# Two-layer gated attention with mixture of experts: preparation pieces rescheduled over the causal stage, two-round inverse roots, key blocks moved by DMA

## The edit

- Each preparation Q2 to Q5 starts at a fixed step (8, 21, 35, 49) and has one piece a step: its stats, std and norm no longer stand in the same steps as the previous preparation's split, copies and turn. The router's pieces stand two steps apart. Q1's pieces are gathered into seven steps, so that its DMA transposes are issued at step 5 instead of step 8. GpSimd's clearing of the value blocks and its band mask move to later, separate steps.
- The inverse root has two rounds (three operations and four) in place of three rounds of three; the seed's argument is scaled by 64/9.
- For the local layer the key blocks `kz` are copied from `kT` by four DMA transfers instead of four VectorE copies for each preparation.
- For the first preparation ScalarE takes the squares that GpSimd took, and the shifted logits are written a few pieces later.

```diff
@@ -32,6 +32,7 @@
 MAGIC = float(0x5F3759DF)
+ROOT = 64.0 / 9.0
@@ -47,6 +48,7 @@
 LAG = 2
+CLEARED, BANDED = (12, 17, 19, 23), 25
@@ -62,7 +64,7 @@
 Q_STEPS = ("stats", "std", "norm", "xT", "project0", "project1", "logits", "swap", "squares", "newton1",
-           "newton2", "newton3", "rotate", "split", "copies", "turn", "kz")
+           "newton2", "rotate", "split", "copies", "turn", "kz")
@@ -106,7 +108,7 @@
     steps += spread(Q(0, "swap", "squares") + Q(0, "logits", "logits") + Q(0, "newton1", "rotate"), weights[:NW])
-    steps += Q(0, "split", "turn") + Q(1, "std", "norm") + weights[NW:] + [("G", -1)] + Q(1, "xT", "xT")
+    steps += Q(0, "split", "copies") + Q(1, "std", "norm") + Q(0, "turn", "turn") + weights[NW:] + [("G", -1)] + Q(1, "xT", "xT")
@@ -117,26 +119,19 @@
-    place(0, [Q(1, "project0", "project1"), Q(1, "logits", "logits") + Q(1, "swap", "squares")] + one_by_one(Q(1, "newton1", "turn")))
+    place(0, [Q(1, "project0", "project1"), Q(1, "swap", "squares"), Q(1, "newton1", "newton1"), Q(1, "newton2", "rotate"),
+              Q(1, "split", "split"), Q(1, "copies", "turn"), Q(1, "logits", "logits")])
...
         place(12 + 3 * i, [[low]])
-    place(10, [Q(2, "stats", "stats"), Q(2, "std", "std"), Q(2, "norm", "norm")])
-    at = 13
-    for qh in range(2, 6):
-        if qh == 4:
-            place(at, one_by_one(R(0, "wT0")))
-            at += 2
-        groups = one_by_one(Q(qh, "xT", "project1") + (Q(qh, "logits", "logits") if qh < 4 else []) + Q(qh, "swap", "turn"))
-        place(at, groups)
+    for qh, at in ((2, 8), (3, 21), (4, 35), (5, 49)):
+        place(at, one_by_one(Q(qh, "stats", "norm")) + [[]] + one_by_one(Q(qh, "xT", "project1") + Q(qh, "swap", "split")))
+        place(at + 13, [Q(qh, "copies", "turn"), Q(qh, "logits", "logits") if qh < 4 else []])
         if qh >= 4:
-            place(at + len(groups) + 3, [Q(qh, "kz")])
-        if qh < 5:
-            place(at + len(groups) - 3, one_by_one(Q(qh + 1, "stats", "norm")))
-        length = len(groups)
-        if qh in (3, 5):
-            place(at, one_by_one(R(qh // 4, "compare", "weigh")))
-        at += length
-    place(at, one_by_one(R(1, "wT0")))
+            place(at + 16, [Q(qh, "kz")])
+    for b, at, turn in ((0, 23, 36), (1, 51, 65)):
+        for i, step in enumerate(R(b, "compare", "weigh")):
+            place(at + 2 * i, [[step]])
+        place(turn, one_by_one(R(b, "wT0")))
@@ -412,6 +407,13 @@
                         v_blocks(b)
+                if k == "kz" and ph == "l":
+                    for t in range(HT):
+                        sp.wait_ge(s_turn[h * HT + t], 16 * (q + 1))
+                    at = h * HT * 128
+                    for c in range(KVH):
+                        sp.dma_start(kz[32 * c:32 * c + 32, b, 4 * h * HT:4 * (h + 1) * HT, WIN * c:WIN * (c + 1)],
+                                     kT[32 * c:32 * c + 32, b, at:at + HT * 128].rearrange("p (n k) -> p n k", k=WIN)).then_inc(s_kz, 16)
@@ -601,7 +603,7 @@
                 if t == 0 and half == 0:
-                    pe.wait_ge(s_kz, 2 * b + 2)
+                    pe.wait_ge(s_kz, 16 * KVH * (2 * b + 2))
@@ -735,6 +737,9 @@
                     nc.scalar.activation(xT[:, :], banks[0], ACT.Copy).then_inc(s_xts, 1)
+                if k == "project1" and qh == 0:
+                    act.wait_ge(s_pev, 2)
+                    nc.scalar.activation(sq[:, :, :], qk[:, :, :], ACT.Square).then_inc(s_sq, 1)
@@ -847,7 +852,8 @@
                         pool.wait_ge(s_stk, qh)
-                    nc.gpsimd.tensor_tensor(sq[:, :, :], qk[:, :, :], qk[:, :, :], ALU.mult).then_inc(s_sq, 1)
+                    if qh > 0:
+                        nc.gpsimd.tensor_tensor(sq[:, :, :], qk[:, :, :], qk[:, :, :], ALU.mult).then_inc(s_sq, 1)
@@ -858,10 +864,10 @@
             def global_step(u):
-                if u == 6:
+                if u in CLEARED:
+                    clear_v_blocks(CLEARED.index(u))
+                if u == BANDED:
                     band_mask()
-                if 8 <= u < 12:
-                    clear_v_blocks(u - 8)
@@ -898,15 +904,20 @@
-            def rsqrt(y, x, n, newton=(0, 1, 2)):
+            def rsqrt(y, x, n, rounds=(0, 1)):
...
                 t0, t1 = ntmp[:, 0, 0:n], ntmp[:, 1, 0:n]
-                if 0 in newton:
+                if 0 in rounds:
                     link(nc.vector.tensor_scalar(y.bitcast(i32), x.bitcast(i32), -0.5, MAGIC, ALU.mult, ALU.add))
-                for _ in newton:
...
                     link(nc.vector.scalar_tensor_tensor(y, t1, 1.5, y, ALU.add, ALU.mult))
+                if 1 in rounds:
+
+                    link(nc.vector.tensor_tensor(t0, y, y, ALU.mult))
+                    link(nc.vector.tensor_tensor(t1, t0, x, ALU.mult))
+                    link(nc.vector.scalar_tensor_tensor(t0, t1, -10.0 / 3.0, t1, ALU.add, ALU.mult))
+                    link(nc.vector.scalar_tensor_tensor(y, t0, 5.0, y, ALU.add, ALU.mult))
@@ -943,11 +954,11 @@
                     link(last)
-                    link(nc.vector.tensor_scalar(rs[:, qh % 2, 2, :], mv[:, :, 1], LN_EPS, None, ALU.add))
+                    link(nc.vector.tensor_scalar(rs[:, qh % 2, 2, :], mv[:, :, 1], LN_EPS, ROOT, ALU.add, ALU.mult))
...
                     link(nc.vector.tensor_tensor(rs[:, qh % 2, 3, :], rs[:, qh % 2, 3, :], mv[:, :, 1], ALU.mult))
-                    link(nc.vector.tensor_scalar(rs[:, qh % 2, 3, :], rs[:, qh % 2, 3, :], RMS_EPS, None, ALU.add))
+                    link(nc.vector.tensor_scalar(rs[:, qh % 2, 3, :], rs[:, qh % 2, 3, :], ROOT * ROOT, ROOT * RMS_EPS, ALU.mult, ALU.add))
@@ -962,7 +973,7 @@
                     link(nc.vector.tensor_reduce(rs[:, qh % 2, 2, :], s4, AXX, ALU.add))
-                    link(nc.vector.tensor_scalar(rs[:, qh % 2, 3, :], rs[:, qh % 2, 2, :], 1.0 / D, RMS_EPS, ALU.mult, ALU.add))
+                    link(nc.vector.tensor_scalar(rs[:, qh % 2, 3, :], rs[:, qh % 2, 2, :], ROOT / D, ROOT * RMS_EPS, ALU.mult, ALU.add))
@@ -1004,13 +1015,11 @@
-                    c = 1.0 / (QKSCALE * QKSCALE)
+                    c = ROOT / (QKSCALE * QKSCALE)
...
                     rsqrt(rn[:, :], msq[:, :], HH, (1,))
-                if k == "newton3":
-                    rsqrt(rn[:, :], msq[:, :], HH, (2,))
@@ -1027,16 +1036,8 @@
                     last.then_inc(s_stk, 1)
-                if k == "kz" and ph == "l":
-                    for t in range(HT):
-                        dve.wait_ge(s_turn[h * HT + t], 16 * (q + 1))
-                    at = h * HT * 128
-                    for c in range(KVH):
-                        last = nc.vector.tensor_copy(kz[32 * c:32 * c + 32, b, 4 * h * HT:4 * (h + 1) * HT, WIN * c:WIN * (c + 1)],
-                                                     kT[32 * c:32 * c + 32, b, at:at + HT * 128].rearrange("p (n k) -> p n k", k=WIN))
-                    last.then_inc(s_kz, 1)
                 if ph == "g":
-                    if k == "logits":
+                    if k == ("turn" if qh == 0 else "logits"):
```

## The program it belongs to

```python
xn = layernorm(x)
s = xn + global_attn(rmsnorm(xn, norm1_w))       # causal over 1024; keys and values through a latent of 32
s = s + local_attn(rmsnorm(s, norm2_w))          # causal, window of 32
# in both: q, k = qk_norm(rope(q)), qk_norm(rope(k)); softmax(q k^T / sqrt(8)) v; then wo
logits = xn @ router_weight.T + router_bias      # top 4 of 8, softmax over the chosen
gate, up = split(einsum('nd,ejd->nej', xn, gate_up_proj) + bias)
act = (min(max(up, -7), 7) + 1) * silu_1.702(min(gate, 7))
y = sum over experts of combine * (act @ down_proj + down_proj_bias)
out = x + s * silu(y)
```

## Baseline

| | before |
|---|---|
| time, median of 3 (lowest to highest) | 458.0 us (454.85 to 459.22) |
| profiled execution: time, span | 460.44 us, 458.7 us |
| granted TensorE clock, mean | 0.894 |
| TensorE matmuls busy | 386.1 us (84%) |
| VectorE busy | 331.1 us (72%) |
| ScalarE busy | 247.7 us (54%) |
| GpSimd busy | 142.6 us (31%) |
| causal stage, first to last exponential | 29.4 to 215 us |
| expert stage | 217 to 458 us |

### Profiler output for the unedited kernel

One profiled execution on the slowest core, in us unless ns is written; L12 is line 12 of the kernel. 1 busy time (PEld: TensorE's weight loads), 2 busy tenths in 40 slices (PEclk: granted clock), 3 DMA queues, 4 the chain that ended last, 5 costly groups with the idle time before them and its releaser, 6 DMA issues.

```text
span 458.7 us, 5849 instructions
## 1 busy us (share of the span) xinstructions
PE 386.1 (84%) x2009; PEld 163.7 (36%) x2009; DVE 331.1 (72%) x743; ACT 247.7 (54%) x303; POOL 142.6 (31%) x154
## 2 busy tenths in 40 slices
PE   1859889979969999699979697599697898989893
PEld 1723223224212323122435243145253354444452
DVE  5876755885882788843967399489697689975875
ACT  1665867976965898597353522332522533544441
POOL 5417765614461523210040440300700400503030
PEclk9965989997996999799979799699798799998997
DMA  6840020011013302021002002202023131200001
GB/s 177 240 59 0 15 46 1 1 44 14 0 31 115 101 9 50 2 59 14 0 1 91 0 2 91 58 1 94 0 73 77 12 91 48 91 0 1 0 2 46
DMA packets 45678, 20.17 MB, mean 44 GB/s; under 512 B 31632, under 2 KB 41536, under 8 KB 45648
## 3 DMA queue, kind: packets, MB, share of 16 engines
q1 hardware_dynamic: 45648, 19.79, 17.3%
HBM read 13.16 MB, written 1.11 MB: 31 GB/s over the span
## 4 chain that ended last, share of the span: by engine, by line
PE 60%; DVE 22%; ACT 7%; issue 6%; POOL 3%; DMA 1%; DVEq 0%; ACTq 0%
PE ps L666 15%; PE ps L694 11%; PE ps L560 11%; PE ps L545 6%; PE ps L509 4%; ACT P L766 2%; ACT L766 2%; PE ps L610 2%; PE ps L626 2%; PE ps L569 2%; ACT P L755 2%; DVE P L1139 2%; DVE P L1148 2%; DVE ntmp L908 2%; DVE stk L1023 1%
## 5 line engine op out<-in xcount | busy, mean ns | idle before, releaser
L755 ACT ACTIVATE P<-ps 128x1024 f32<-128x1024 f32 x144 | 138.9, 1025 | 42.0 <-PE ps L545 40.9
L783 ACT ACTIVATE P<-ps,gub 128x512 f32<-128x512 f32 x64 | 43.9, 687 | 91.2 <-PE ps L666 88.8
L877 POOL TENSOR_TENSOR P<-P,band 128x512 f32<-128x512 f32 x32 | 41.7, 1322 | 155.9 <-ACT P L766 155.5
L560 PE MATMUL ps<-P,v 128*32 128x512 f32 x576 | 84.4, 662 | 1.5 <-POOL P L870 1.4
L1139 DVE TENSOR_SCALAR P<-ps,gub 128x512 f32<-128x512 f32 x64 | 47.8, 746 | 38.1 <-PE ps L666 37.4
L694 PE MATMUL ps<-P,dnT 128*128 128x512 f32 x128 | 71.6, 645 | 0.0
L545 PE MATMUL ps<-qkT 32*128 32x512 f16 x288 | 53.2, 421 | 11.6 <-DMA qkT<-stk 6.0
L870 POOL TENSOR_SCALAR_AFFINE_SELECT P<-P 128x1024 f32<-128x1024 f32 x32 | 37.9, 1203 | 68.1 <-ACT P L755 68.1
L666 PE MATMUL ps<-xh,guh 128*128 128x512 f16 x128 | 52.1, 407 | 1.4 <-DVE P L1139 1.4
L666 PE MATMUL ps<-xl,guh 128*128 128x512 f16 x128 | 52.0, 406 | 0.0
L666 PE MATMUL ps<-xh,gul 128*128 128x512 f16 x128 | 51.6, 403 | 0.0
(11 more groups left out here) (141 smaller groups left out, 495.5 us busy)
## 6 DMA issues: line engine op xcount, KB each, us to landing
wb<-combine_rows SPq DMA_DIRECT2D x8, 1024.0 KB, 5.3
P<-_L_ffn_gate_up_proj_dram SPq DMA_DIRECT2D x4, 512.0 KB, 6.6
xs<-in_L_attn_hidden_dram SPq DMA_DIRECT2D x4, 256.0 KB, 3.9
P<-in_L_ffn_down_proj_dram SPq DMA_DIRECT2D x1, 1024.0 KB
qkT<-stk SPq DMA_TRANSPOSE x32, 2.5
vb<-v SPq DMA_DIRECT2D x32, 8.0 KB, 1.9
out_dram<-pair_gt SPq DMA_DIRECT2D x2, 256.0 KB, 2.3
out_dram<-pair_eq SPq DMA_DIRECT2D x2, 256.0 KB, 2.2
```

What stands on the lines that cost most here:

```text
L560: last = nc.tensor.matmul(OB[p % 2][32 * c:32 * c + 32, :], v[:, b, kt, c, :], P[:, u % 4, c * 512:(c + 1) * 512], start=first, stop=u in ...
L755: nc.scalar.activation(P[:, u % 4, part * 1024:(part + 1) * 1024], PAIR[part], ACT.Exp, scale=EXP_SCALE).then_inc(s_ex, 1)
L783: nc.scalar.activation(act_in[:, n % 4, :], RING[(2 * n) % 3], ACT.Silu, scale=ALPHA / ACC, bias=gub[:, e, i:i + 1]).then_inc(s_gs, 1)
L877: nc.gpsimd.tensor_tensor(p, p, inside, ALU.mult).then_inc(s_lmk, 1)
```

## Forecast, written ahead of the run

The prediction took ScalarE's exponentials (133.2 us) as the causal stage's floor, with VectorE's chain of waits behind its holes. It summed 458 - 16.5 - 1 - 2 to about 438 us, range 428 to 449, chance of faster 0.92.

## Measured

Change in run time: +1.7%.

| | before | after |
|---|---|---|
| time, median (lowest to highest), 4 runs each | 456.94 us (454.85 to 459.22) | 464.87 us (463.71 to 466.95) |
| ratio, 95% interval | | 1.0174 (1.0128 to 1.022) |
| profiled execution: span | 458.7 us | 462.0 us |
| first exponential | 29.4 us | 27.4 us |
| end of the causal stage (table load for the first expert activation) | 217.4 us | 210.8 us |

The changed kernel is slower by 1.7%. In the profiled executions the head is 2.0 us shorter, the causal stage 4.6 us shorter (188.0 to 183.4 us), and the expert stage 9.9 us longer. The last row of the table gives away more than the two stages before it brought.

The account below looks back on a forecast made before the run.

Parts of the forecast that it names:

- Key blocks by DMA take 4.9 us off VectorE in the causal stage and as much in the expert stage, which gains 2 us: Local layer's key blocks: DMA relieves VectorE of 4.9 us in each of the two stages; expert stage gains 2 us.
- The way to the other side: Pieces still collide with masks and output tiles; key-block packets delay combine rows and local stage: about 463 us; slower 0.03.
- Half of the 34 us of idle time in the causal stage closes, 16 to 17 us: Causal stage: exponentials need about 142 us instead of 176, ceiling 34 us; half counted on, 16 to 17 us.
- The mechanism: Causal stage: consecutive preparations' VectorE pieces delay the residual TensorE needs, waits at most 3.2 us; separating them closes most holes.
- GpSimd's masks remain: Causal stage: masks on GpSimd stay, one reason for counting on only half of the 34 us.
- The head brings about 1 us: Head, where VectorE never pauses: two operations fewer in each of two roots, squares off GpSimd, about 1 us.
- The sum: Whole kernel: 458 less 16.5 (causal stage), 1 (head) and 2 (expert stage), about 438 us.

## Looking back

### Why the prediction was wrong

The main cause of the measured outcome: the local layer's key blocks of batch 1 are moved by DMA behind 16 value-block transfers in the same queue, which take 10.4 us to issue, and TensorE stands for 11.1 us until they land. With the key blocks alone moved back to VectorE the changed kernel took 452.45 us instead of 464.87, and TensorE went on to the same scores without a gap; the kernel before with only the key blocks moved to DMA took 466.09 us against 457.62.

Two steps of the prediction failed: one set the sign of the outcome, the other was the largest term of the sum.

- *Key blocks by DMA take 4.9 us off VectorE in the causal stage and as much in the expert stage, which gains 2 us.* This is the step that failed in its sign. It counted the copies only as load on VectorE and did not ask when the result is needed and what stands ahead of it in its new place. In VectorE's order the copies stood between other pieces of the same batch; in SyncE's order they stand behind the value blocks, which the step "turn" of the same preparation issues. In the profiled executions the expert stage went from 241.3 to 251.2 us; with the copies back on VectorE it took 237.0 us. The load was misread too: eight copies took 4.9 us in the causal stage, where four of them ran beside GpSimd, but the eight in the expert stage took 2.3 us, not as much again.
- *The way to the other side.* The prediction did name the DMA queue, with 463 us, but the wrong way round: it feared that the key blocks would hold up the combine rows through their many small packets. That 463 us lies near the 464.87 us measured is luck. The runs show that the key blocks were held up, and by the issuing of other transfers, not by their own packets: issued ahead of the value blocks, the same transfers cost 1.7 us of waiting and the kernel took 455.5 us. About 0.65 us of issuing for each of the 16 (10.4 us / 16) is the price. The Trainium skill, "DMA: Bandwidth & Descriptors", section "Issuing engines are not separate DMA queues", says that the sequencer's time to initiate a DMA "is usually small relative to the DMA itself". Here it was a third for one transfer (0.65 us, against 1.9 us from issue to landing), and sixteen in a row made the issuing the larger part.
- *Half of the 34 us of idle time in the causal stage closes, 16 to 17 us.* This was the largest term, and no run with the new order as it was made shows more than 4.6 us of it. ScalarE's wait for scores, which was to be halved, went from 40.9 to 39.9 us over the execution, and to 42.9 and 43.5 us in two other profiled executions with the new order. The stage shortened by 4.6 us in the profiled execution, and by 0.9 to 1.2 us in those two others (186.8 and 187.1 us against 188.0). The old order with the key blocks by DMA took 181.6 us there. So it is not shown that the new order shortened the stage at all. The mechanism was right for the waits it named and wrong for the sum of them: the waits for VectorE's residual fell from 6.4 to 3.2 us and those for the transposed queries and keys from 6.0 to 1.9 us, but others came in their place. The new steps 14, 27 and 41 put a preparation's squares and cosine products, 3 to 3.6 us of GpSimd, directly ahead of the masks of the diagonal tiles at steps 15, 28 and 42; TensorE's waits for masks rose from 1.4 to 9.7 us, 7.0 us of them at these three places, and the granted clock was 0.83 in the windows of 10 us that hold or follow them. With Q2 to Q4 one step later, so that the masks go first, the waits for masks were 2.4 us, ScalarE's wait for scores 34.7 us, the stage 178.7 us and the kernel 459.84 us, 5.0 us less than the changed kernel, although the wait for the key blocks remained. The prediction named "GpSimd's masks remain" as a reason for taking half, but did not lay the new steps of GpSimd's pieces beside the steps of the diagonal tiles, which the diff alone would have allowed.
- *The head brings about 1 us.* Right in sign, 2.0 us in size: the first exponential starts at 27.4 us in place of 29.4 in all four profiles that have the new head. Which of its parts brought it (two-round roots, ScalarE's squares, the new order there) is not shown.
- *The sum.* Without the key blocks' part the change gained 5 to 6 us (452.45 against 457.62 us; by the ratio 6.2, between 4.0 and 8.4), where the head and the causal stage were put at 17.5; with it, it costs 8.

What stays open: how much the new order is worth in the causal stage, and how much of the remaining idle time belongs to each wait. Profiled executions with the same order of that stage and the key blocks by DMA differ by 3.7 us (183.4 and 187.1), so terms of a few us there can't be read from single profiles. Open, too, is why the key blocks by DMA cost 12.4 us with the new order and 8.5 us with the old one, for waits of 11.1 and 10.8 us. In the old order they relieved VectorE of copies that took 4.9 us in the causal stage, in the new one of 2.3 us; that this is the reason is not shown.

### What to carry to other kernels

Moving work from a busy engine to a DMA queue moves it into another order: look up what the queue issues just ahead of it, multiply the number of transfers by the issuing time of one, and compare with the moment of first use. Before counting on idle time that a new order is to fill, check after the change whether the idle time itself fell, and not only whether the old holes are gone. When the pieces of a side job are moved in steps, check every engine that takes part, not the busiest alone: a piece of 3.5 us on an engine that idles half the time still delays what stands behind it. A wait that the profile puts down to "issue" can hide a DMA, as the 11.1 us here did, when the matmul behind it takes an operand that comes by DMA; the queue's own row of the timeline shows which one.

### What the runs showed of the hardware that was not expected

Transfers of many small packets were no slower to land than others: a key-block transfer of 32 KB lands 2.0 us after its issue, a value-block transfer of 8 KB 1.9 us, a transfer of 256 KB to the output 2.2 us. (The key blocks' 16 transfers add 8,448 packets and 0.5 MB to the queue's totals, 45,648 to 54,096 packets; that is 528 packets for each transfer, of about 62 bytes.)

Four small copies on VectorE took 3.8 us while GpSimd was busy, and four of the same shape 1.17 us while it was idle, both in the kernel before:

```profile
179.20 1.62 POOL L850 TENSOR_TENSOR sq<-qk 128x640 f32<-128x640 f32 x1 [9.70 <-DVE v L987]
180.78 1.98 POOL L854 TENSOR_TENSOR rot<-qk,k 128x640 f32<-128x640 f32 x1
...
181.61 3.80 DVE L1035 COPY kz<-qkT 32x512 f16<-32x512 f16 x4
...
208.60 1.17 DVE L1035 COPY kz<-qkT 32x512 f16<-32x512 f16 x4
```

Over the execution one of these copies took 285 ns in the median and 1,302 ns at most. The Trainium skill, "SBUF — State Buffer", section "Who interferes with whom", says that copies on VectorE that enter a two-port mode contend with GpSimd for a shared port pair, so that one of the two blocks. The stretched copies agree with that, though no run here isolates it.
